# Splitting one load in ten of a convolution kernel into four transfers of 112, 7, 7 and 2 partitions

## The diff under test

Where an image lies in slot 0 of the ring (images 0, 5, ..., 60: 13 of 64), its first half is loaded with four DMAs in place of one. They cover partitions 0 to 111, 112 to 118, 119 to 125, and 126 to 127, are issued one after the other on SyncE's queue, and each adds 16 to the same semaphore; the engines that wait for this half wait for four times the count. The other 115 loads and all stores stay.

```diff
+        SHARED = ((0, 0),)
+
+        def rows(c, t):
+
+            return ((0, 112), (112, 119), (119, 126), (126, P)) if (slot(c), t) in SHARED else ((0, P),)
+
+        def arrived(c, t):
+
+            return landed(c) * len(rows(c, t))
...
             def load(c, t):
-                sp.dma_start(img[:, slot(c), t, :], x_v[num(c) * CT + t]).then_inc(load_done[slot(c)][t], 16)
+                for a, b in rows(c, t):
+                    sp.dma_start(img[a:b, slot(c), t, :], x_v[num(c) * CT + t][a:b]).then_inc(load_done[slot(c)][t], 16)
...
             def pool_blocks(c, t):
-                dve.wait_ge(load_done[slot(c)][t], landed(c))
+                dve.wait_ge(load_done[slot(c)][t], arrived(c, t))
...
             def shift(c, t):
-                pe.wait_ge(load_done[slot(c)][t], landed(c))
+                pe.wait_ge(load_done[slot(c)][t], arrived(c, t))
...
                 if part == 0:
                     act.wait_ge(shift_read, num(c) * CT + t + 1)
-                    act.wait_ge(load_done[slot(c)][t], landed(c))
+                    act.wait_ge(load_done[slot(c)][t], arrived(c, t))
```

## What the kernel has to compute

```python
# x: (64, 256, 64, 64) float32
def _L0_conv_ref(features, w1, b1, w2, b2, w3, b3):
    fs = features.reshape(B, Cc, 8, H // 8, 8, W // 8).mean(axis=(3, 5))      # 8 x 8 positions
    ...                                                                     # the 3 x 3 neighbours of each
    pairs = jnp.concatenate([broadcast(center), nb], axis=-1)
    h = jax.nn.relu(jnp.einsum('bnkf,fh->bnkh', pairs, w1) + b1)
    h = jax.nn.relu(jnp.einsum('bnkh,hg->bnkg', h, w2) + b2)
    rel = jnp.einsum('bnkg,gc->bnkc', h, w3) + b3
    agg = rel.mean(axis=2)
    ...
    return jax.image.resize(agg, (B, Cc, H, W), method='bilinear')

x = x + _L0_conv_ref(_gn(x), ...)       # _gn: group norm, 32 groups, over the whole image
```

## Where the time went without the edit

| | |
|---|---|
| median of 3 runs | 1289.83 us |
| the profiled execution's own time | 1291.71 us |
| its span in the profile | 1289.9 us |
| DMA, mean over the span | 539.27 MB in 38640 packets, 418 GB/s |
| VectorE (DVE) busy | 1120.9 us, 87% |
| TensorE (PE) busy | 1006.8 us, 78% |
| ScalarE (ACT) busy | 993.5 us, 77% |
| GpSimd (POOL) busy | 928.5 us, 72% |
| mean granted clock of TensorE | 0.927 |

### One profiled run, no edit

One profiled execution on the slowest core, in us unless ns is written; L12 is line 12 of the kernel. 1 busy time (PEld: TensorE's weight loads), 2 busy tenths in 40 slices (PEclk: granted clock), 3 DMA queues, 4 the chain that ended last, 5 costly groups with the idle time before them and its releaser, 6 DMA issues.

```text
span 1289.9 us, 18501 instructions
## 1 busy us (share of the span) xinstructions
PE 1006.8 (78%) x4539; PEld 626.7 (49%) x4539; DVE 1120.9 (87%) x642; ACT 993.5 (77%) x1729; POOL 928.5 (72%) x1604
## 2 busy tenths in 40 slices
PE   2888888878878887887887887787788778877885
PEld 2545455445544554554554544455455444544452
DVE  5699999888988988889888888898888989888884
ACT  4888888877877877778778787787787868777772
POOL 1688887786776767777777677777776767776784
PEclk9999999898898888889889888989988989898897
DMA  9999999999999999999999999999999999999898
GB/s 345 427 408 419 429 430 431 430 430 430 429 430 430 431 429 431 430 430 421 426 425 428 418 420 424 424 419 427 426 413 423 428 412 423 427 417 423 363 379 340
DMA packets 38640, 539.27 MB, mean 418 GB/s; under 512 B 4454, under 2 KB 5734, under 8 KB 5734
## 3 DMA queue, kind: packets, MB, share of 16 engines
q1 hardware_dynamic: 21351, 291.58, 54.5%
q10 hardware_dynamic: 17271, 247.48, 44.9%
HBM read 270.60 MB, written 268.44 MB: 418 GB/s over the span
## 4 chain that ended last, share of the span: by engine, by line
DMA 62%; POOL 10%; PE 9%; issue 8%; ACT 6%; DVE 2%; POOLq 0%; ACTq 0%; SPq 0%
DMA out_dram<-img 38%; DMA img<-x_dram 24%; ACT junk L448 4%; POOL h L626 2%; PE l_ps L356 2%; POOL h L614 2%; PE up_ps L376 2%; PE l_ps L347 2%; DVE block_sum L251 2%; POOL img L661 1%; POOL stack L654 1%; POOL rest L645 1%; POOL nb_sum L636 1%; PE small_ps L328 1%; ACT h L486 1%
## 5 line engine op out<-in xcount | busy, mean ns | idle before, releaser
L269 DVE SCALAR_TENSOR_TENSOR img<-img,bias_sb,up_ps 128x1024 f32<-128x1024 f32 x448 | 556.1, 1276 | 140.6 <-PE up_ps L376 138.8
L251 DVE TENSOR_REDUCE block_sum<-img 128x64 f32<-128x4096 f32 x128 | 564.8, 4413 | 17.7 <-DMA img<-x_dram 17.7
L448 ACT ACTIVATE junk<-img,shift 128x2048 bf16<-128x2048 f32 x256 | 510.5, 1994 | 7.6 <-ACT shift L438 2.1
L376 PE MATMUL up_ps<-up_sb,stack 120*128 120x512 bf16 x1024 | 308.6, 410 | 96.5 <-ACT lift_sb L515 54.9
L626 POOL TENSOR_TENSOR h<-h 128x256 f32<-128x256 f32 (+2 forms) x384 | 193.4, 504 | 199.5 <-ACT h L486 179.4
L347 PE MATMUL l_ps<-h,w_sb 128*128 128x288 f32 x1024 | 295.4, 437 | 35.1 <-ACT h L477 28.4
L347 PEld LDWEIGHTS l_ps<-h,w_sb 128*128 128x128 f32 x1024 | 200.3, 203 | 135.1 <-issue 46.9
L614 POOL TENSOR_TENSOR h<-neigh,centre 128x192 f32<-128x192 f32 x384 | 206.8, 574 | 5.1 <-ACT neigh L469 4.3
L376 PEld LDWEIGHTS up_ps<-up_sb,stack 120*128 120x128 bf16 x1024 | 92.4, 112 | 216.5 <-issue 132.1
L356 PE MATMUL l_ps<-w_sb,nb_sum 128*120 128x256 f32 x512 | 154.5, 456 | 13.3 <-POOL nb_sum L636 13.1
L661 POOL TENSOR_TENSOR img<-img,lift_sb 128x1024 f32<-128x1024 f32 x64 | 151.7, 2370 | 1.3 <-ACT lift_sb L515 1.3
(11 more groups left out here) (29 smaller groups left out, 752.9 us busy)
## 6 DMA issues: line engine op xcount, KB each, us to landing
img<-x_dram SPq DMA_DIRECT2D x128, 2048.0 KB, 16.0
out_dram<-img ACTq DMA_DIRECT2D x118, 2048.0 KB, 25.2
out_dram<-img SPq DMA_DIRECT2D x10, 2048.0 KB, 13.7
up_sb<-up_w_dram SPq DMA_DIRECT2D x1, 960.0 KB, 23.0
w_sb<-w_dram SPq DMA_DIRECT2D x1, 512.0 KB, 13.5
w_sb<-w_dram SPq DMA_DIRECT2D x2, 256.0 KB, 22.1
group_sb<-group_w_dram SPq DMA_DIRECT2D x1, 128.0 KB, 2.5
bias_sb<-biases_dram ACTq DMA_DIRECT2D x1, 3.0 KB, 2.3
```

What stands on the lines that cost most here:

```text
L251: nc.vector.tensor_reduce(block_sum[:, slot(c), t, :].rearrange("p (a b) -> p a b", a=GRID), img[:, slot(c), t, :].rearrange("p (a r b s) ...
L269: nc.vector.scalar_tensor_tensor(out=pix, in0=pix, scalar=b3_sb[:, t:t + 1], in1=up_ps[:, q % 2, :], op0=ALU.add, op1=ALU.add).then_inc(ad ...
L376: mm = nc.tensor.matmul(up_ps[:, q % 2, b * 512:(b + 1) * 512], stack[:, half * C + t * P:half * C + (t + 1) * P], up_sb[:, pix:pix + 512] ...
L448: nc.scalar.activation(junk[:], img[:, slot(c), t, part * SQ:(part + 1) * SQ], ACT.Square, bias=shift64[:, slot(c), t:t + 1], scale=-64.0, ...
```

## A guess before measuring

The prediction took loads and stores on the full DMA engines as the bound: 1290 us plus 11 us (15.9 us for 26 extra rows on two engines, less 5 us partly hidden) gave 1301 us, range 1281 to 1307 us.

## Timing with the edit

Run time went up by 4.5%.

| | before | after |
|---|---|---|
| median | 1291.6 us (6 runs, 1288.75 to 1294.15) | 1348.36 us (6 runs, 1341.67 to 1353.19) |
| ratio to before | | 1.0447, 95% interval 1.0426 to 1.0468 |
| profiled execution: own time, span | 1291.71 us, 1289.9 us | 1341.67 us, 1339.9 us |
| DMA, mean over the span | 418 GB/s | 402 GB/s |
| VectorE busy | 1120.9 us | 1120.1 us |

The change costs 57 us, where 11 us were forecast. It moves the same bytes and leaves the compute work as it was. The profiled execution is the shortest of the six, so the profile shows 50 of the 57 us (spans of 1339.9 and 1289.9 us).

The account below looks back on a forecast made before the run.

Parts of the forecast that it names:

- The loads and stores bound this kernel: From 100 to 1150 us the 16 DMA engines have a share of 1.01; VectorE is busy 264.39 of 300 us.
- The packets go by rows, and 7 rows occupy seven engines: Changed loads: each 16 KB row is one packet; 7 rows occupy at most seven engines, 2 rows two.
- A row takes one engine 0.61 us: All large transfers: a 16 KB row takes one engine 16384 x 16 / 429 GB/s = 0.61 us.
- 26 rows more on two engines: 13 changed loads each put two extra rows on the two fullest engines, assumed always the same: 15.9 us.
- a deduction: 5 us taken off: some backlog can hide where engines are not full, or if the two were ahead before.
- The three extra issues: Three more DMA issues per changed load, a third of a microsecond each, on an idle queue.
- The strongest way to the other side: Engines given fewer rows were the slowest; 13 rows fewer give back 7.9 us, so 1282 us; chance of faster 0.34.
- the relieved engines: The nine engines that carry seven rows of a changed load instead of eight, 13 rows fewer over the kernel.

## Afterwards

### Why the prediction named the right side by another mechanism, and missed the size

The prediction was wrong: 1301 us was forecast, with a range from 1281 to 1307 us, and 1348.36 us was measured. It priced the change as more rows on two of the 16 DMA engines.

The main cause of the loss is the cut through the partitions itself. When a load of 2 MB is cut by partitions, its rows reach SBUF more slowly, although the engines are no less busy. At the start of the kernel, from 4 to 12 us, when only loads are under way, the kernel before moved 424 GB/s and the change 240 GB/s; with the changed load cut into 64 and 64 partitions it was 221 GB/s, half. With the changed load cut into 112 and 16 partitions, so that the engines can have eight rows each, the kernel still took 1331.09 us against 1292.02 us, 39 of the 57 us. Cut into 64 and 64 partitions it took 1340.66 us. With one DMA of 128 partitions that read its rows from twice the DRAM area it took 1291.03 us against 1291.07 us, and with halves of 64 partitions that each read from the whole DRAM tile 1340.69 us; so it is the SBUF side, not the DRAM side. That engines meet at shared places there fits the halved bandwidth, but no run shows a single place or a single engine.

- The loads and stores bound this kernel: right. Compute work was the same (VectorE busy 1120.1 us after, 1120.9 us before), and the packets on the DMA engines took 40 us longer on an engine in the mean.
- The packets go by rows, and 7 rows occupy seven engines: the count fits. The page after has 208 = 13 x (7 + 7 + 2) more completion packets.
- A row takes one engine 0.61 us, any row: this step failed. The 0.61 us is the time of a row in a kernel in which all large DMAs have 128 partitions. The sum used it as a property of the engine, also for the seven rows per engine in the 112 partitions, and so put the cut itself at nothing. In fact a row of the first changed load took about 1.25 us with halves of 64 partitions (16384 x 16 x 1.05 / 221 GB/s, 1.05 being the share of the engines), and with the change made the time that an engine spends in packets rose from 1282.2 to 1322.5 us with the same data. The page of before could not show this, since it has no large load by fewer partitions.
- 26 rows more on two engines cost 26 x 0.61 = 15.9 us, 11 us after a deduction: oversized. With the load left whole and 26 further rows of 16 KB copied by DMAs that use two engines each, the kernel took 1298.23 us against 1291.77 us, 6.5 us. The same copies spread over all engines already cost 4.6 us (1296.57 against 1292.02 us), so little is left for the unequal share.
- The three extra issues are free, on an idle queue: not shown. On the chain that ended last, SyncE's queue stands for 2% of the span after and 0% before, which includes issues other than these. Cut into four DMAs by columns, with the same partitions on every engine, the kernel lost 13 us (1305.32 us against 1292.02 us), but its packets are also a quarter as large.
- The strongest way to the other side, that the relieved engines were the slowest and 7.9 us come back: not seen. A gain of that size could hide under a loss of 57 us; no run relieved those engines alone. The Trainium skill's statement in "DMA: Bandwidth & Descriptors", "Latency and other measured facts", that engines 7 and 15 are usually slower, is neither borne out nor refuted here; the section ties its best guess of the cause to DMAs that GpSimd issues, and this kernel's are issued by SyncE and ScalarE.

That the forecast named the slower side was therefore largely luck. The mechanism that it priced was worth 6.5 us at the most in the run made for it, and the loss came from one that it had not priced.

The parts do not add up cleanly: 39 us for the cut into two with equal work, 6.5 us for the copies on two engines, and up to 13 us for further DMAs make 58.5 us, near the 57 us, but the last was measured with smaller packets, the first has a further DMA in it as well, and the three may overlap. Between the cut into two and the change as made lie 17 us; how they divide between unequal work, two more DMAs and rows that are even worse placed was not separated.

### What to carry to other kernels

Where the DMA engines are full, cut a transfer by columns rather than by partitions, or leave it whole: a cut through the partitions in one load of ten cost 39 to 57 us of 1292 us, a cut into four by columns 13 us. Balance the rows over the engines only after asking where those rows land; with equal counts (112 and 16 partitions) most of the loss was still there: ratio 1.0326, 1.0284 to 1.0367. Look at a stretch where the changed transfer runs alone: there the halves of 64 partitions moved 221 GB/s against 424, while over the whole span the mean hid it at 403 against 418. And read the share beside the bandwidth: a share that stays at 1.01 while the bandwidth falls from 431 to 388 GB/s says that the packets got slower, not that engines wait.

### What the runs showed of the hardware

- With the split loads the packets of the stores get slow too. In the trace's packet records from about 90 us of the span on, packets of 16 KB on SyncE's queue (the loads, but for the last ten stores) that took 0.7 us or more were 584 of 16128 before and 1570 of 16210 after; those on ScalarE's queue (stores) 35 of 14659 before and 627 of 14848 after. The median stays at 0.611 us in both.
- Two adjacent rows of 16 KB, copied from DRAM to DRAM, were cut into 16 packets of 2 KB (416 more packets for 26 DMAs); two rows that are not adjacent went as two packets on two engines (52 more completion packets). The same 32 KB went to 16 engines or to two by how the rows lie, and the small packets on the page are the way to see it.
- Loads alone, cut into halves of 64 partitions, moved 221 GB/s at a share of 1.05, and whole loads 424 GB/s at 1.00: half the bandwidth from engines that are as busy.
- Two engines were given 26 further rows, 15.9 us of work at 0.61 us, for 6.5 us of time, if they were the same two each time; why the rest does not show in the time stays open.
